# A node's edge to itself, taken from its own row on chip instead of from its edge list

**Trace summary.** One profiled execution on the slowest core, in us unless ns is written; L12 is line 12 of the kernel. 1 busy time (PEld: TensorE's weight loads), 2 busy tenths in 40 slices (PEclk: granted clock), 3 DMA queues, 4 the chain that ended last, 5 costly groups with the idle time before them and its releaser, 6 DMA issues. The chain is left out here.

```text
span 13647.4 us, 110661 instructions
## 1 busy us (share of the span) xinstructions
PE 2172.3 (16%) x7368; PEld 1387.0 (10%) x7368; DVE 6276.6 (46%) x21488; ACT 2019.3 (15%) x6078; POOL 8953.0 (66%) x9285
## 2 busy tenths in 40 slices
PE   8730000000010000000000000003111123333334
PEld 6620000000000000000000000001000012222223
DVE  9991233333344444444444444311111137777765
ACT  0000000000011000000011111101000024444443
POOL 0017576776756777776667777677777757777775
PEclk9755555555555555555555555555555555555555
DMA  0002233333212222222111111112222224444442
GB/s 10 0 18 35 34 27 27 27 28 27 27 22 29 31 34 33 33 33 31 27 26 27 27 27 27 26 26 72 49 49 49 49 70 107 107 107 108 108 101 65
DMA packets 1057053, 602.10 MB, mean 44 GB/s; under 512 B 796178, under 2 KB 898595, under 8 KB 1056593
## 3 DMA queue, kind: packets, MB, share of 16 engines
q0 software_dynamic: 324416, 431.92, 19.6%
q1 hardware_dynamic: 618299, 106.17, 4.7%
q10 hardware_dynamic: 114256, 63.22, 1.6%
HBM read 512.85 MB, written 87.65 MB: 44 GB/s over the span
## 5 line engine op out<-in xcount | busy, mean ns | idle before, releaser
L932 POOL DMA_INDIRECT got<-gat_tab,list x3472 | 3300.8, 951 | 1354.5 <-issue 1025.9
L932 POOL DMA_INDIRECT got<-rel_tab,list x1736 | 1736.5, 1000 | 698.6 <-issue 472.1
L932 POOL DMA_INDIRECT got<-h_tab,list x1736 | 1661.7, 957 | 714.8 <-issue 519.1
L932 POOL DMA_INDIRECT got<-gcn_tab,list x1736 | 1642.0, 946 | 609.2 <-issue 520.8
L1631 DVE TENSOR_REDUCE chunk_sum<-got 128x64 f32<-128x256 f32 (+1 forms) x460 | 253.8, 552 | 1672.0 <-DMA got<-gcn_tab,list 1548.9
L1018 DVE TENSOR_TENSOR prod<-got,h 128x256 f32<-128x256 f32 (+1 forms) x460 | 190.5, 414 | 1403.1 <-DMA got<-h_tab,list 1292.4
L1378 DVE COPY e<-top 128x4 f32 (+1 forms) x920 | 201.8, 219 | 1296.1 <-DMA got<-gat_tab,list 1014.4
L1516 ACT ACTIVATE p<-e 128x20 f32<-128x20 f32 (+3 forms) x920 | 195.6, 213 | 3938.6 <-DVE e L1397 3769.1
L2062 PE MATMUL p_gate<-got,ident 128*128 128x256 f32 (+1 forms) x920 | 539.4, 690 | 1459.6 <-DVE gate L1899 1459.0
L533 POOL DMA_INDIRECT info_tab<-info,rank_i x98 | 125.4, 1280 | 976.7 <-DVEq L511 947.2
L1569 PE MATMUL p_t<-ident,hg 128*128 128x128 f32 x98 | 24.6, 429 | 4653.7 <-DVEq L1478 4653.7
(11 more groups left out here) (386 smaller groups left out, 8496.4 us busy)
## 6 DMA issues: line engine op xcount, KB each, us to landing
own<-own_tab SPq DMA_DIRECT2D x460, 160.5 KB, 2.4
got<-gat_tab,list POOLq DMA_INDIRECT x3472
rel_tab<-rows ACTq DMA_DIRECT2D x98, 386.0 KB, 2.8
got<-h_tab,list POOLq DMA_INDIRECT x1736
got<-gcn_tab,list POOLq DMA_INDIRECT x1736
got<-rel_tab,list POOLq DMA_INDIRECT x1736
own_tab<-own ACTq DMA_DIRECT2D x98, 160.5 KB, 3.1
chunks_src<-rows_src SPq DMA_DIRECT2D x505, 4.5 KB
```

Source lines behind the costliest of these rows:

```text
L932: pool.indirect_dma_start(r.got[:, q, j, :], None, table, at(r.lists[s][:, c, j:j + 1]))\
```

**Old kernel.**

| | us |
|---|---|
| median of 3 runs (lowest, highest) | 13626.35 (13626.08, 13631.95) |
| the profiled execution | 13649.17 |
| its span, first to last instruction | 13647.4 |
| cosine pass, first to last gather | 1595.7 to 3949.8 |
| first and second GAT pass | 4163.5 to 6447.5, 6493.8 to 8800.1 |
| GCN pass | 8849.5 to 11051.3 |
| relation pass | 11145.6 to 13486.4 |

**Task.**

```python
h = relu(layernorm(x)); x = x + L0(h, src, dst)            # cosine attention, softmax over the edges of a source
h = relu(layernorm(x)); x = x + L1(h, edge_index, ...)     # two GAT convolutions (4 heads, then 1)
h = relu(layernorm(x)); x = x + L2(h, edge_index, W, b)    # GCN
h = relu(layernorm(x)); x = x + L3(h, ..., src, dst, etype)  # relation layer: a gate by edge type, softmax over the edges
```

**Patch.**

`leave_out` is new in `build_chunks`. It finds, for each node with at most 32 edges, the first list entry that is an edge to the node itself, takes it out of `wide`'s decoded entries by moving the later ones up by one, notes it in `lists.loop` (1 or 0 per node) and takes it off `deg_r`. For the list by destination it also notes the edge's type in `k.loop_type`. Only then do `places` and `fill` run, list by list. What the left-out edge adds is put into the starting values: `cosine_open` for the cosine pass, `k.times = loop + 1` on the node's own row for the GAT and GCN passes, and `own_edges` for the relation layer, which runs in the GCN pass behind the turns of the next group.

```diff
+            def leave_out(w):
+                deg_r, loop = w.lists.deg_r, w.lists.loop
+                ch.link(nc.vector.tensor_scalar(few[:, :], deg_r[:, :], float(WIDE), None, ALU.is_le))
+                ch.link(tt(few[:, :], few[:, :], deg_r[:, :], ALU.mult))
+                ch.add(tt(valid[:, :, :], slot, per_slot(few), ALU.is_lt))
+                dve.wait_ge(w.wide_in, 16 * BLOCKS)
...
+                ch.link(nc.vector.tensor_tensor_scan(v2(seen), v2(valid), v2(mine), 0.0, ALU.mult, ALU.max))
+                ch.link(nc.vector.tensor_reduce(loop[:, :], seen[:, :, :], AX, ALU.max))
...
+                ch.link(nc.vector.copy_predicated(mine[:, :, 0:WIDE - 1], seen[:, :, 0:WIDE - 1].bitcast(I32),
+                                                  code[:, :, 1:WIDE]))
+                ch.link(tt(deg_r[:, :], deg_r[:, :], loop[:, :], ALU.subtract))
+                dve.sem_inc(w.deg_ready, 1)
...
-            for w in made:
-                places(w)
             dve.wait_ge(blocks_ready, len(made))
             for w in made:
+                leave_out(w)
+                places(w)
                 fill(w)
                 overflow(w)
...
+def cosine_open(nc, k, state, own_hn, size):
+            ch.link(tt(state[:, :, 0:D], own_hn[:, :, :], own_hn[:, :, :], ALU.mult))
+            nc.vector.tensor_reduce(dot[:, :], state[:, :, 0:D], AX, ALU.add).then_inc(dot_ready, 1)
+            dve.wait_ge(weight_ready, 1)
+            ch.link(tt(state[:, :, D], weight[:, 0, :], k.at_src.loop[:, :], ALU.mult))
+            ch.link(tt(weight[:, 1, :], state[:, :, D], size[:, :, 0], ALU.mult))
+            ch.link(tt(state[:, :, 0:D], own_hn[:, :, :], bc(weight[:, 1, :].unsqueeze(2), [P, BLOCKS, D]), ALU.mult))
...
-        fetch_rows(nc, k, k.own_h, 2 * D, [(own_hn, 0, D), (x, D, D)], k.at_src, FIRST)
-        clear(nc, [(state[:, :, :], 0.0)])
+        fetch_rows(nc, k, k.own_h, OWN, [(own_hn, 0, D), (x, D, D), (size, 2 * D, 1)], k.at_src, FIRST)
+        cosine_open(nc, k, state, own_hn, size)
...
+            def own_edges(g):
+                for j in range(GROUP):
+                    z = j % 2
+                    dve.wait_ge(loop_made, g * GROUP + j + 1)
+                    ch.add(nc.vector.scalar_tensor_tensor(out=score[:, :], in0=p_f[z][:, 0:D], scalar=0.0,
+                                                          in1=k.att_a99[:, :], op0=ALU.max, op1=ALU.mult))
...
+                    dve.sem_inc(loop_used, 1)
+                dve.sem_inc(gate_ready, 1)
...
+                dve.wait_ge(tanh_ready, g + 1)
...
+            group(0)
+            close(0)
+            with dve.Fori(1, TURNS) as g:
+                group(g)
+                own_edges(g - 1)
                 close(g)
+            own_edges(TURNS - 1)
...
+                    for j in range(GROUP):
+                        y, z = j % 2, j % 2
+                        pe.wait_ge(loop_used, g * GROUP + j + 1)
+                        nc.tensor.matmul(p_f[z][:, :], hT[y * D:(y + 1) * D, j // 2, :], k.w_loop[y * D:(y + 1) * D, :],
+                                         start=True, stop=False)
+                        nc.tensor.matmul(p_f[z][:, 0:AW], k.ones[y * D:y * D + 1, :], k.own_bias[y * D:y * D + 1, 0:AW],
+                                         start=False, stop=True).then_inc(loop_made, 1)
...
+                def tanhs(g):
+                    act.wait_ge(gate_ready, g + 1)
+                    nc.scalar.activation(tanh[:, :, :], gate[:, :, :], ACT.Tanh, scale=0.5).then_inc(tanh_ready, 1)
```

More of the change, by code:

```diff
@@ L51 @@
 INFO = 8
+OWN = 2 * D + 1
 AW = D + 1
@@ L802, in _ @@
                                      tail[:, :, :]).then_inc(tail_out, 16)
-            for w in made:
-                tab, ctl_i, row_i = w.lists.chunk_tab, w.lists.ctl_i, w.lists.row_i
+                row_i = w.lists.row_i
                 long_blocks = sp.value_load(ctl_i[0:1, 2:3], min_val=1, max_val=BLOCKS)
@@ L1276, with __init__ @@
 class After:
-    def __init__(self, vec, heads, c, x, weights, wide, columns, state, table):
+    def __init__(self, vec, heads, c, x, weights, wide, columns, table):
         self.bias, self.gain, self.shift = vec
@@ L1323, in gat_edges @@
             hT = m.sb("hT", [P, GROUP // 2, P])
+            rows = m.sb("rows", [P, GROUP, after.wide])
             p_t, p_o = m.ps("p_t", [P, GROUP // 2, P]), m.ps("p_o", [P, 2, GROUP // 2 + 1, P])
@@ L1485, in finish @@
                 dve.wait_ge(made, g + 1)
-                after.rows(dve, ch, blocks, p_o[:, :, 0:GROUP // 2, 0:after.wide].rearrange("p y j w -> p j y w"))
+                dve.wait_ge(stored, g * 16 + 16)
+                dve.sem_inc(r.tick, 1)
+                after.rows(dve, ch, blocks, p_o[:, :, 0:GROUP // 2, 0:after.wide].rearrange("p y j w -> p j y w"),
+                           rows[:, :, :])
                 dve.sem_inc(finished, 1)
@@ L1537, in store @@
                 act.sem_inc(r.tick, 1)
-                act.dma_start(by_rank(after.table)[:, blocks, :], after.state[:, blocks, 0:after.columns])\
+                act.dma_start(by_rank(after.table)[:, blocks, :], rows[:, :, 0:after.columns])\
                     .then_inc(stored, 16)
@@ L1660, in _, with group @@
+            def group(g):
                 t0, t1 = group_turns(dve, lists, g)
@@ L1711, in _ @@
                         act.dma_start(k.own_tab[blk].rearrange("a p c -> p (a c)"), own[w][:, :]).then_inc(out[w], 16)
+                group(0)
+                with act.Fori(1, TURNS) as g:
+                    tanhs(g - 1)
+                    group(g)
+                tanhs(TURNS - 1)
                 for j in range(HELD):
@@ L1725, in _, with gat_open @@
             dve.wait_ge(numbered, 1)
-def gat_open(nc, k, heads, c, state, own_dst, top):
+def gat_open(nc, k, heads, c, rows, state, own_dst, top):
     HW = heads * (c + 1)
@@ L1755, in _ @@
         def _(dve):
-            nc.vector.tensor_scalar(root[:, 0, :], k.at_dst.deg_r[:, :], 1.0, None, ALU.add).then_inc(deg_ready, 1)
+            nc.vector.scalar_tensor_tensor(out=root[:, 0, :], in0=k.at_dst.deg_r[:, :], scalar=1.0,
+                                           in1=k.at_dst.loop[:, :], op0=ALU.add, op1=ALU.add).then_inc(deg_ready, 1)
             dve.wait_ge(root_ready, 1)
@@ L2274, in second_rows @@
                                                        [P, GROUP // 2, 2, HW2 + 2]), ALU.add))
+                    ch.add(nc.vector.tensor_tensor(state2[:, blocks, :], rows[:, :, 0:HW2],
+                                                   bc(k.times[:, blocks].unsqueeze(2), [P, GROUP, HW2]), ALU.mult))
                     ch.add(nc.vector.tensor_copy(own_dst2[:, blocks, :], rows[:, :, HW2 + 1:HW2 + 2]))
@@ L2284, in other_layers, with third_rows @@
                               after if part.writes else None)
[L2286 to L2288 removed]
+            after = After(vec(2), 1, D, x, k.w_gcn, D, D, k.gcn_tab)
+            def third_rows(dve, ch, blocks, made, rows):
                 pairs = lambda t: t.rearrange("p (j y) w -> p j y w", y=2)
[L2290 to L2291 removed]
+                full = [P, GROUP, D]
+                ch.link(nc.vector.tensor_tensor(pairs(rows), made, pairs(bc(dis[:, blocks].unsqueeze(2), full)),
+                                                ALU.mult))
+                ch.link(nc.vector.tensor_tensor(gcn_state[:, blocks, :], rows, bc(k.times[:, blocks].unsqueeze(2), full),
+                                                ALU.mult))
             after.rows = third_rows
@@ L2296, in other_layers @@
                           after if part.writes else None)
-        for part in short_first:
-            gcn_edges(nc, k, part, gcn_state, k.gcn_tab,
-                      (x, h, dis, k.vec["L2_gnn_b"]) if part.writes else None)
         with ExitStack() as ctx2:
@@ L2304, in other_layers @@
             state, top = m2.sb("rel_state", [P, BLOCKS, AW]), m2.sb("rel_top", [P, BLOCKS])
-            clear(nc, [(state[:, :, :], 0.0), (top[:, :], MINUS)])
+            for part in short_first:
+                gcn_edges(nc, k, part, gcn_state, k.gcn_tab,
+                          (x, h, dis, k.vec["L2_gnn_b"], state, top) if part.writes else None)
             for part in PARTS:
```

151 lines of the change are left out of this document (112 added, 39 removed).

**Effect.** The edit saved 2.2% of the run time.

The changed kernel takes 13330.83 us (median of 4 runs, 13325.45 to 13332.53) against 13626.22 for the kernel before: 0.9782 of it (95% interval 0.977 to 0.9795), 295.4 us less. The profiled execution took 13332.53 us and spans 13330.8.

A forecast was written before the change was run, and what follows sets the result against it. The prediction took the edge passes to be bound by the number of GpSimd's gathers. With 306.8 us added and 630.9 removed, -324 from the runs' median 13626.35 gave 13302 us, range 13215 to 13430.

The forecast's parts named there:

- Turns: Five edge passes: shorter lists remove 6 turns (96 gathers) a pass; with fewer chunk-row writes, 630.9 us removed, bounds 600 to 645.
- The term of the second list: build_chunks, list by destination: nothing covers leave_out, 42 us, and places now lies behind it, 14; together 56 us added.
- The cover by the first list's gathers: build_chunks: leave_out of the list by source runs while GpSimd still issues window gathers, so that work is covered.
- Starting values: Ahead of the passes: cosine_open +15.7 us, gat_open +7.5, w_loop and the like 0.6; GAT finish and stores +20.
- finish and the store: GAT passes' group ends: one more instruction in finish, 15 us, and some 5 for store waits; +20 (14 to 28).
- idle time below 0.3 us between blocks: Sign in own_edges: VectorE sets the pace at 1.9 us a block, waiting less than this between blocks.
- table loads: ScalarE alternating between Tanh and Sqrt, 1.283 us a load: priced at nothing; if not hidden, 15 us.
- term of 187: own_edges at GCN group ends: GpSimd waits 31 us a group, 6 times in the loop; +187 us (141 to 240).
- Hidden own edges: First rival, GCN pass: the ring's four buffers hide own_edges, -187 us, giving 13115; 3 in 100.
- Pace of 3.80: Second rival, GCN pass: own_edges runs at row-making's 3.80 us a block, 186 us more, giving 13488; 7 in 100.
- One stop per block: Third rival, own_edges: VectorE's unrolled code stops 4.50 us at each block, costing 441 us, giving 13743; 2 in 100.
- Lists not shorter: Fourth rival, edge passes: the lists do not get shorter, the gain of 631 us is missing, giving 13933; 1 in 100.

The follow-up runs named there:

- full_lists: Changed kernel, but the own edge is found and stays in the lists, so all added work stands beside the full number of gathers: 13948.70 us, 1.0234 of the kernel before.
- first trace: The kernel before, unchanged, in the profile shown ahead of the prediction: this execution took 13649.17 us and spans 13647.4.
- src_late: Changed kernel with VectorE held back in build_chunks until the window gathers of both lists have landed: 13350.45 us, 0.9807 of the kernel before.
- third column of the table: Span cut at each pass's first gather, changed kernel's trace against the second trace of the kernel before: sum -302.9 us.
- own_later: Changed kernel with own_edges moved behind earlier turns: three plain turns, four blocks in each of three turns, then two and the rest: 13155.27 us, 0.9663.
- second trace: The kernel before, unchanged, profiled once more: 13635.47 us, spanning 13633.7.

**Why the prediction was right, point by point.**

**Turns.** The counts came out as the rule of places gave them, 1640 a pass, and the turns kept their length, so six turns a pass went at 20.0. full_lists confirms the size by itself, 616 against 631. The 15 that are missing stand in two places that the sum did not have: the six turns of 21.73 us, 10 us, and the relation pass. The relation pass gave 118.8 instead of 126: its turns are 21.07 long in place of 21.00. In the other kernels with short lists they are 20.98 to 21.07, in the two other traces with full lists 21.00 to 21.01; what the difference is was not tested.

**leave_out.** The term of the second list was 56 us; from the first list's overflow to the second's it is 55.9 longer (1400.98 to 1481.36, against 1383.13 to 1407.59 in the first trace). Two rows of VectorE's timeline of the changed kernel, which mark it:

```profile
1400.98 0.17 DVE L803 CAST x_code<-x_wide 128x4 f32<-128x4 uint16 x1 [89.97 <-DMA x_wide<-by_src,x_first_i]
...
1481.36 0.17 DVE L803 CAST x_code<-x_wide 128x4 f32<-128x4 uint16 x1 [2.71 <-DMA x_wide<-codes,x_first_i]
```

The gathers were delayed by 18.7 (147.3 against 128.6) where 14 was taken. The added time beside them was right, 36.6 us of large instructions against 10.7 (twelve of them from 1251.11 to 1305.77, a reduction left out), and so was nearly the rate, 18.7 / 25.9 = 0.72 against 0.68; the 3 us that the sum took off for work behind the last gather were wrong, none of it stood there. The cover by the first list's gathers held, as src_late shows.

**Starting values.** Between the two lists' end and the first cosine gather, 15 more, ahead of the first GAT pass 6.7, as summed. By the third column of the table the two GAT passes gave back 108.0 + 106.5 of the 240 for their turns, so 25.5 were added there where 20 was taken; 7 of these are the four turns of 21.73, which leaves 18.5 for finish and the store.

**own_edges.** The size was right, 31.2 us a group (54.17 - 23.0), but two steps of it were wrong and cancelled. The sum had 1.9 us a block by VectorE, with TensorE at 1.53 behind it. The timeline, VectorE then TensorE, in the last group but one of the pass:

```profile
10826.28 0.23 DVE L1746 SCALAR_TENSOR_TENSOR score<-p_f,att_a 128x64 f32<-128x64 f32 x1 [0.48 <-PE p_f L1810]
...
10827.62 0.15 DVE L1755 TENSOR_TENSOR own_e<-own_e,p_f 128x1 f32<-128x1 f32 x1
10828.26 0.23 DVE L1746 SCALAR_TENSOR_TENSOR score<-p_f,att_a 128x64 f32<-128x64 f32 x1 [0.49 <-PE p_f L1810]
```

```profile
10826.06 1.44 PE L1808 MATMUL p_f<-w_loop,hT 64*128 64x321 f32 x2
10827.43 0.68 PE L1810 MATMUL p_f<-own_bias,ones 1*128 1x65 f32 x2
10828.04 1.44 PE L1808 MATMUL p_f<-w_loop,hT 64*128 64x321 f32 x2
```

VectorE's own part of a block is 1.49, from 10826.28 to 10827.77, and not 1.9. The pace is 1.98, and TensorE sets it: VectorE waits 0.48 to 0.49 for p_f at nearly every block, while TensorE goes 1.37 + 0.61 without a pause. So the sign of an idle time below 0.3 us between blocks did not come. The sum had scaled the second matmul with its columns, 65 / 321 of 1.27 = 0.26; it takes 0.61. Its two weight loads (128 columns each) take 0.50 us together, as long as those of the matmul of 321 columns beside it, so a part of its time did not shrink with the columns. The table loads, priced at nothing, did cost nothing here: in seven groups VectorE waited for Tanh once, 0.2 us. And of the six group ends in the loop only five are followed by gathers; the sixth delays the relation layer's start instead. The term of 187 is 156 in the turns and 31 in the tail, with the same sum. Row-making fell to 3.05 a block (8959.53 to 8962.58 above), not 2.8, so the tail got 10 back instead of 14. The pass and its end together came to +75.7 against the first trace and +79.8 against the second, where +73 was summed; two turns of 21.73 and these 4 us make up the difference.

**The rivals.** Hidden own edges: out at the place where the change put them; own_later shows that they can be hidden at another. Pace of 3.80: out, it is 1.98; the range's upper end took in 128 of the 186 us to this rival, two thirds and not half. One stop per block: out, there is none between blocks. Lists not shorter: out by the count.

**From the span to the time.** The forecast, 13302, lies 28.8 under the median, inside its range. That the sum of 324 agrees with the first trace to 7 us is luck: that execution lay 22.8 over the median of the runs, and its surplus stands in the 316.6 as if the change had saved it. Against the second trace the sum is off by 21, against the medians by 28.6. The sum itself took over next to nothing of the long execution, since its turns are 0.04 us longer and 24 of them went; so it was right to subtract it from the median, and 13649.17 - 324 = 13325 would have been nearer to the result for a wrong reason. What missed are terms. By full_lists half of it is the turns, 616 in place of 631, and half the added work, 320 in place of 307. By the third column of the table, some 10 us are the six turns of 21.73, 7 the relation pass, 4 the row-making at the end of the GCN pass and 2 the lists. The terms for which the prediction gave bounds lie within them. The 7 us that are left between the second trace and the medians are the scatter of one execution: that trace, too, lay 6.9 over the median of its chip's runs.

**What to carry to other kernels.**

Work on an engine that others wait for is paid only beyond what the ring in front of it covers, here 13.4 to 14.9 us once per place; so many small absences are free where one long one is not, as long as the producer of what is consumed there has finished by then. Where a pass is bound by issuing gathers, price a change by counting gathers from the data, and every addition by whether it stands inside a turn, at a group's end or outside the passes. A difference between two single traces carries the scatter of both, here some 20 us: before a sum is called right because it fits such a difference, compare it with the medians, and with a run that keeps the cost and takes away the gain.

**What the runs showed of the hardware.**

Which of VectorE's instructions hold up GpSimd's indirect DMAs, and by how much, in the timeline of both engines in build_chunks of the changed kernel:

```profile
1252.93 3.43 DVE L670 TENSOR_TENSOR wide<-code,node 128x3136 f32<-128x3136 f32 x1
1254.02 3.15 POOL L619 DMA_INDIRECT wide<-codes,first_i  x1 [0.30 <-issue]
...
1263.60 6.69 DVE L676 TENSOR_TENSOR_SCAN h<-valid,x 128x3136 f32<-128x3136 f32 x1
1264.40 6.64 POOL L619 DMA_INDIRECT wide<-codes,first_i  x1 [0.30 <-issue]
1270.33 3.42 DVE L677 TENSOR_REDUCE loop_src<-h 128x98 f32<-128x3136 f32 x1
1271.35 0.94 POOL L619 DMA_INDIRECT wide<-codes,first_i  x1 [0.30 <-issue]
1272.59 0.94 POOL L619 DMA_INDIRECT wide<-codes,first_i  x1 [0.30 <-issue]
1273.78 1.79 DVE L686 COPY x<-code 128x3136 f32<-128x3136 f32 x1
1273.84 2.55 POOL L619 DMA_INDIRECT wide<-codes,first_i  x1 [0.30 <-issue]
```

A gather beside a tensor_tensor of 3.43 us took 3.15, one beside the scan of 6.69 took 6.64, one beside a copy of 1.79 took 2.55, each ending some 0.8 us behind the instruction; beside the reduction of 3.42 two ran at their usual 0.94. The Trainium skill ("SBUF — State Buffer", "Who interferes with whom") says that copies and casts can contend with GpSimd, that an instruction with two SBUF inputs contends with a GpSimd instruction that reads SBUF, and that tensor_reduce on this chip never contends; the trace agrees on the copy and the reduction, and shows gathers held up beside instructions with two inputs. The same section infers that a tensor_tensor does not stall a DMA issued from GpSimd; the 3.15 us beside one differ from that, and the measurement decides here. Beside the 36.6 us of instructions that contend, GpSimd lost 26.0, 0.71 of their time and not all of it; a gather's own 0.94 lies partly in that time, but whether this is the reason was not tested.
